# Projections and attention of a transformer block rebuilt: first norm under the weight means, four heads per attention step, ScalarE copies out of PSUM

## What was changed

The four stages become two. (1) The 48 tiles of the qkv weights are summed on ScalarE while VectorE does the first norm in the same stage; the last eight tiles stay in the on-chip memory and are rounded from there. The means of the output weights are taken during the projection, those of the down weights during the attention (8 tiles) and the up projection (24 tiles). (2) In the projection ScalarE rounds the weights in two passes and VectorE only clips them; the rotation is four VectorE operations, its result is turned by TensorE after the next row tile's matmuls, and ScalarE copies it out. v stays on chip. (3) The attention runs 16 steps of four heads: the mask is added by a matmul, one VectorE reduction takes the maxima of four heads from three PSUM banks, eight exponentials read PSUM, and ScalarE copies the turned probabilities out of PSUM before it starts the next step's exponentials. The later stages are the same, with their fences renumbered. The removed loops are those of the kernel above; of the new lines, the core:

```diff
+    mring = [PV(96 + 8 * i, 128, 2048, F32) for i in range(4)]
+    wfix = [PV(32 + 8 * i, 128, 2048, F32) for i in range(8)]
...
+    vS = PV(96, 128, 8 * D, BF16).rearrange("p (t f) -> p t f", t=8)
+    qring = [PV(128 + 8 * i, 128, 2048, F32) for i in range(3)]
+    wq2 = [PV(152 + 16 * i, 128, 8192, BF16) for i in range(2)]
...
+        for i in range(48):
+            if i < 40:
+                if i >= 4:
+                    e.wait_ge(S("mean_abs"), i - 3)
+                e.dma_start(out=mring[i % 4], in_=wq_u[8 + i]).then_inc(S("mean_ld%d" % (i % 4)), 16)
+            else:
+                e.dma_start(out=wfix[i - 40], in_=wq_u[i - 40]).then_inc(S("wfix_ld%d" % (i - 40)), 16)
...
+        for n in range(8, 48):
+            m = n - 8
+            if m >= 3:
+                e.wait_ge(S("qk_a"), n - 4)
+            e.dma_start(out=qring[m % 3], in_=wq_u[n]).then_inc(S("qw_ld%d" % (m % 3)), 16)
...
+        for i in range(96):
+            w, tc = i // NTC, i % NTC
+            if tc == 0:
+                e.wait_ge(S("qk_quant"), 4 * (w + 1))
+            if 4 <= i < 68:
+                e.wait_ge(S("qk_ev"), i - 3)
+            elif i >= 68:
+                e.wait_ge(S("v_ev"), i - 67)
+            for k in range(KD):
+                mm = e.matmul(pm[i % 4][:], actT[:, k, tc, :], wq2[w % 2][:, k * 512:(k + 1) * 512],
+                              start=k == 0, stop=k == KD - 1)
+            mm.then_inc(S("qk_mm"), 1)
+            if 1 <= i <= 64:
+                e.wait_ge(S("ropeQ"), i)
+                e.wait_ge(S("tr_cp"), ntr - 1)
+                transposes(e, ntr % 2, ropeQ[(i - 1) % 2], 4).then_inc(S("tr"), 1)
+                ntr += 1
...
+        def at_scores(u):
+            b, g = u // 4, u % 4
+            t0, t1 = 2 * b, 2 * b + 1
+            if u >= 2:
+                e.wait_ge(S("at_ev"), 2 * (u - 1))
+                n = ctx_turned(u - 2)
+                if n is not None:
...
+            sb = 3 * (u % 2)
+            e.matmul(pm[sb][:], identb, mask0.unsqueeze(1).broadcast_to([128, 4, 128]), start=True, stop=False)
+            for h in range(4):
...
+            for p in range(2):
+                e.matmul(pm[sb + 1 + p][:], identb, mask1.unsqueeze(1).broadcast_to([128, 2, 256]),
+                         start=True, stop=False)
+                for hh in range(2):
+                    h = 4 * g + 2 * p + hh
+                    mm = e.matmul(pm[sb + 1 + p][:, hh * 256:(hh + 1) * 256], qT[:, h, t1, :],
+                                  kT[:, h, t0:t0 + 2, :].rearrange("p t c -> p (t c)"), start=False, stop=hh == 1)
+            mm.then_inc(S("at_s"), 1)
...
+        def at_values(u):
+            b, g = u // 4, u % 4
+            sb = 3 * (u % 2)
+            P, PT = Pb[u % 2], PTb[u % 2]
+            t_p0, t_p1 = pm[sb].bitcast(BF16), pm[sb + 1].bitcast(BF16)
+            e.wait_ge(S("at_exp"), 8 * u + 4)
+            for h in range(4):
+                tr = e.transpose(t_p0[:, h * 128:(h + 1) * 128], P[:, h * 128:(h + 1) * 128], identb)
+            tr.then_inc(S("at_tr"), 1)
+            e.wait_ge(S("at_exp"), 8 * u + 8)
+            for h in range(8):
+                tr = e.transpose(t_p1[:, h * 128:(h + 1) * 128], P[:, 512 + h * 128:512 + (h + 1) * 128], identb)
+            tr.then_inc(S("at_tr"), 1)
+            c0, c1 = pm[sb + 2], pm[6 + u % 2]
+            e.wait_ge(S("at_cp"), 2 * u + 1)
+            for h in range(4):
+                vh = slice((4 * g + h) * 128, (4 * g + h + 1) * 128)
+                mm = e.matmul(c0[:, h * 128:(h + 1) * 128], PT[:, h * 128:(h + 1) * 128], vS[:, 2 * b, vh],
+                              start=True, stop=True)
+            mm.then_inc(S("at_pv"), 1)
+            e.wait_ge(S("at_cp"), 2 * u + 2)
...
+            mm.then_inc(S("at_pv"), 1)
...
+        at_scores(0)
+        for u in range(16):
+            if u < 15:
+                at_scores(u + 1)
+            at_values(u)
+            if ctx_turned(u) is not None:
+                turn_ctx(ctx_turned(u), u)
...
+            e.activation(out=sink, in_=src, func=AF.Abs, accum_out=msum[:, i:i + 1]).then_inc(S("mean_abs"), 1)
+
+        for i in range(48):
+            if i < 40:
+                e.wait_ge(S("mean_ld%d" % (i % 4)), 16 * (i // 4 + 1))
+                mean_unit(i, mring[i % 4], sink_s)
+                tc = i // 5
+                s1, ssq, m_, var_, al, nb, r2_, tmp, m1_, mh, c_ = lnc[tc]
...
+                        e.wait_ge(S("l1_ssq"), tc)
+                    e.activation(out=sqs, in_=x_s[tc % 2], func=AF.Square, accum_out=ssq).then_inc(S("l1_ssq"), 1)
+                elif i % 5 == 1:
...
+        def round_unit(n):
+            w, c = n // 4, n % 4
+            if n < 8:
+                src = wfix[n]
+            else:
+                m = n - 8
+                src = qring[m % 3]
+                e.wait_ge(S("qw_ld%d" % (m % 3)), 16 * (m // 3 + 1))
+                e.wait_ge(S("qk_mm"), 8 * (w - 1))
+            A(e.activation(out=src, in_=src, func=AF.Identity, scale=sw["qkv"], bias=cMAG))
+            A.wait()
+            e.activation(out=wq2[w % 2][:, c * 2048:(c + 1) * 2048], in_=src, func=AF.Identity,
+                         bias=cNMAG).then_inc(S("qk_a"), 1)
+
+        e.wait_ge(S("sw"), 1)
+        e.wait_ge(S("y_st0"), 16 * NTC // 2)
+        e.wait_ge(S("y_st1"), 16 * NTC // 2)
+        round_unit(2)
+        round_unit(3)
+        for i in range(97):
+            w, tc = i // NTC, i % NTC
+            if 1 <= i <= 64:
+                j = i - 1
+                e.wait_ge(S("tr"), TR_QK + i)
+                h0 = (j // NTC % 4) * 4
+                e.activation(out=(qT if j < 32 else kT)[:, h0:h0 + 4, j % NTC, :],
+                             in_=ptb[j % 2][:, 0:512].rearrange("p (h c) -> p h c", h=4), func=AF.Copy).then_inc(
+                                 S("tr_cp"), 1)
...
+            if w < 11 and tc in (0, 1, 3, 4):
+                round_unit(4 * (w + 1) + (0, 1, 3, 4).index(tc))
+            if w < 8 and tc >= 6:
+                n = 2 * w + tc - 6
+                e.wait_ge(S("om_ld%d" % (n % 4)), 16 * (n // 4 + 1))
+                mean_unit(48 + n, mring[n % 4], qscr)
...
+        def at_exp(u):
+            sb = 3 * (u % 2)
+            P = Pb[u % 2]
+            e.wait_ge(S("at_bias"), u + 1)
+            if u >= 2:
+                e.wait_ge(S("at_tr"), 2 * (u - 1))
+            bi, rs = biasc[u % 2], rsumc[u % 2]
+            for h in range(4):
+                e.activation(out=P[:, h * 128:(h + 1) * 128], in_=pm[sb][:, h * 128:(h + 1) * 128], func=AF.Exp,
+                             bias=bi[:, h:h + 1], scale=RSC, accum_out=rs[:, h:h + 1]).then_inc(S("at_exp"), 1)
+            for h in range(4):
+                e.activation(out=P[:, 512 + h * 256:512 + (h + 1) * 256],
+                             in_=pm[sb + 1 + h // 2][:, (h % 2) * 256:(h % 2 + 1) * 256], func=AF.Exp,
+                             bias=bi[:, 4 + h:5 + h], scale=RSC, accum_out=rs[:, 4 + h:5 + h]).then_inc(S("at_exp"), 1)
+
...
+        def at_turned(u):
+            sb = 3 * (u % 2)
+            PT = PTb[u % 2]
+            e.wait_ge(S("at_tr"), 2 * u + 1)
+            if u >= 2:
+                e.wait_ge(S("at_pv"), 2 * (u - 1))
+            e.activation(out=PT[:, 0:512], in_=pm[sb].bitcast(BF16)[:, 0:512], func=AF.Copy).then_inc(S("at_cp"), 1)
+            e.wait_ge(S("at_tr"), 2 * u + 2)
+            e.activation(out=PT[:, 512:1536], in_=pm[sb + 1].bitcast(BF16), func=AF.Copy).then_inc(S("at_cp"), 1)
+
+        at_exp(0)
+        for u in range(16):
+            at_turned(u)
+            if u < 15:
+                at_exp(u + 1)
+            if u >= 4 and u % 4 < 2:
+                ctx_round(2 * (u // 4 - 1) + u % 4)
+            if u % 2 == 0:
+                n = u // 2
+                e.wait_ge(S("am_ld%d" % (n % 2)), 16 * (n // 2 + 1))
+                mean_unit(64 + n, aring[n % 2], aring[n % 2])
...
+        def clip_unit(n):
+            w, c = n // 4, n % 4
+            dst = wq2[w % 2][:, c * 2048:(c + 1) * 2048]
+            e.wait_ge(S("qk_a"), n - 1)
+            ts(dst, dst, 1.0, -1.0, ALU.min, ALU.max).then_inc(S("qk_quant"), 1)
...
+                    e.wait_ge(S("ropeQ"), i)
+                C(tt(rA, ps4, cs, ALU.mult))
+                tt(rB, ps4, sn, ALU.mult).then_inc(S("qk_ev"), 1)
+                C.wait()
+                e.wait_ge(S("qk_ev"), i + 1)
+                if i >= 2:
+                    e.wait_ge(S("tr"), TR_QK + i - 1)
+                C(tt(rQ[i % 2][:, :, 0, :], rA[:, :, 0, :], rB[:, :, 1, :], ALU.add))
+                tt(rQ[i % 2][:, :, 1, :], rA[:, :, 1, :], rB[:, :, 0, :], ALU.add).then_inc(S("ropeQ"), 1)
+            if w < 11 and tc in (2, 3, 5, 6):
+                clip_unit(4 * (w + 1) + (2, 3, 5, 6).index(tc))
...
+        def at_max(u):
+            sb = 3 * (u % 2) * 512
+            e.wait_ge(S("at_s"), u + 1)
+            C(red(rmaxc, pall[:, sb:sb + 1536].rearrange("p (b c) -> p b c", b=12), ALU.max))
...
```

(222 more changed lines are left out.)

353 lines of the change are left out of this document (98 added, 255 removed).

## The computation

```python
def _weight_quant(w):
    scale = 1.0 / jnp.maximum(jnp.mean(jnp.abs(w)), 1e-05)
    return jnp.clip(jnp.round(w * scale), -1, 1) / scale
...
h = rmsnorm(x, attn_norm_w)                  # x is already layer-normed
qkv = bitlinear(h, qkv_w).reshape(B, S, 3, NH, HD)   # D = 2048, 16 heads of 128
...
q = apply_rope(q, cos, sin)
k = apply_rope(k, cos, sin)
...
scores = jnp.einsum('bnhqd,bnhkd->bnhqk', qb, kb) * scale   # blocks of 256 rows
scores = jnp.where(causal, jnp.finfo(scores.dtype).min, scores)
attn = jax.nn.softmax(scores, axis=-1)
ctx = jnp.einsum('bnhqk,bnhkd->bnhqd', attn, vb)
...
x1 = x + bitlinear(ctx, o_w)
```

## Baseline

| what | value |
|---|---|
| time, median of 3 | 4576.13 us (4573.28 to 4664.83) |
| profiled execution | 4583.45 us; span of its slowest core 4581.5 us |
| spans of all cores | 4552.6 to 4581.5 us |
| busy share of the span | PE 63%, PE weight load 31%, DVE 49%, ACT 28%, POOL 2% |
| chain that ended last, by engine | PE 61%, DVE 20%, DMA 9%, ACT 4% |
| HBM read, written | 518.85 MB, 37.75 MB |

### Its profile

How to read it: one execution, slowest core, us unless ns; L and a number is a source line. 1 busy time by engine, 2 the same in 40 slices (tenths; PEclk the granted TensorE clock), 3 DMA queues, 4 the chain that set the end, 5 groups by cost and what they waited for, 6 DMA issues and landing times.

```text
span 4581.5 us, 45301 instructions; the slowest of 8 cores (4552.6 to 4581.5 us)
## 1 busy us (share of the span) xinstructions
PE 2896.1 (63%) x15769; PEld 1425.1 (31%) x15769; DVE 2244.7 (49%) x3399; ACT 1283.7 (28%) x1321; POOL 75.9 (2%) x132
## 2 busy tenths in 40 slices
PE   0000035545455222263799929949999999999999
PEld 0000012212122111122344414425555555555554
DVE  0003754454533555546211177466666666665565
ACT  4543200000000111101111100036666666654443
POOL 0000000000000000000000000000000000000000
PEclk9999987878777555586899959969999999999999
DMA  7874222121121000135544416333333333344443
GB/s 249 270 257 174 84 83 72 37 74 37 37 92 65 10 10 10 46 117 177 106 78 75 72 38 211 135 131 134 134 138 135 133 138 137 131 151 164 163 166 119
DMA packets 115183, 525.97 MB, mean 115 GB/s; under 512 B 11920, under 2 KB 16400, under 8 KB 68624
## 3 DMA queue, kind: packets, MB, share of 16 engines
q1 hardware_dynamic: 98576, 464.35, 29.6%
q0 software_dynamic: 16384, 58.73, 6.1%
HBM read 518.85 MB, written 37.75 MB: 121 GB/s over the span
## 4 chain that ended last, share of the span: by engine, by line
PE 61%; DVE 20%; DMA 9%; ACT 4%; issue 4%; DVEq 1%; SPq 0%; ACTq 0%; POOLq 0%
PE pm L545 19%; PE pm L479 10%; PE pm L578 10%; PE pm L402 9%; DVE arena L768 8%; DVE arena L765 5%; PE pm L504 4%; DMA arena<-wqkvT 4%; PE pm L527 4%; DVE arena L764 3%; DMA arena<-wdn_u 3%; DVE arena L771 2%; PE pm L366 2%; ACT arena L592 2%; PE pm L457 2%
## 5 line engine op out<-in xcount | busy, mean ns | idle before, releaser
L768 DVE TENSOR_TENSOR arena<-arena 128x2048 bf16<-128x2048 bf16 (+6 forms) x912 | 1031.7, 1131 | 118.6 <-DVE arena L768 46.1
L545 PE MATMUL pm<-arena 128*128 128x512 bf16 x4096 | 906.8, 380 | 0.0
L366 PE MATMUL pm<-arena 128*128 128x128 bf16 x960 | 121.1, 287 | 798.8 <-ACT arena L630 221.1
L402 PE MATMUL pm<-arena 128*128 128x512 bf16 x1536 | 422.2, 441 | 223.8 <-DVE arena L768 223.8
L545 PEld LDWEIGHTS pm<-arena 128*128 128x128 bf16 x4096 | 395.9, 98 | 454.5 <-issue 2.5
L694 ACT ACTIVATE arena<-arena 128x2048 bf16<-128x2048 f32 x192 | 366.7, 1910 | 581.4 <-DVE arena L768 568.6
L578 PE MATMUL pm<-arena 128*128 128x512 bf16 x2048 | 452.5, 379 | 0.5 <-DVE arena L768 0.5
L479 PE MATMUL pm<-arena 128*128 128x512 bf16 x2048 | 444.1, 380 | 13.5 <-DMA arena<-wup_u 13.5
L768 DVE TENSOR_TENSOR arena<-arena,pm 128x512 f32<-128x512 f32 (+1 forms) x350 | 221.7, 682 | 375.5 <-PE pm L479 373.2
L697 ACT ACTIVATE arena<-arena 128x2048 bf16<-128x2048 f32 x192 | 366.7, 1910 | 57.1 <-PE pm L545 31.0
L366 PEld LDWEIGHTS pm<-arena 128*128 128x128 bf16 x960 | 85.2, 126 | 860.3 <-issue 858.8
(11 more groups left out here) (86 smaller groups left out, 1737.5 us busy)
## 6 DMA issues: line engine op xcount, KB each, us to landing
arena<-wgu_u SPq DMA_DIRECT2D x128, 1024.0 KB, 4.8
arena<-wdn_u SPq DMA_DIRECT2D x64, 1024.0 KB, 5.7
arena<-wpr_u SPq DMA_DIRECT2D x64, 1024.0 KB, 4.9
arena<-wqkvT SPq DMA_DIRECT2D x48, 1024.0 KB, 5.6
arena<-wqkvT SPq DMA_DIRECT2D x24, 2048.0 KB, 9.8
arena<-wup_u POOLq DMA_DIRECT2D x64, 512.0 KB, 5.1
arena<-woT SPq DMA_DIRECT2D x16, 1024.0 KB, 5.8
arena<-x SPq DMA_DIRECT2D x16, 1024.0 KB, 8.0
```

Of the source, the lines that this page charges most:

```text
L366: i = e.transpose(ptb[bank][:, j * 128:(j + 1) * 128], src[:, j * 128:(j + 1) * 128], identb)
L402: mm = e.matmul(pm[i % 4][:], actT[:, k, tc, :], wqh[k // 8][:, (k % 8) * 512:(k % 8 + 1) * 512], start=k == 0, stop=k == KD - 1)
L545: mm = e.matmul(pm[o % 5][:], kc(wqg[u % 3])[:, k, :], actT[:, k, th * 4:th * 4 + 4, :].rearrange("p t c -> p (t c)"), start=k == 0, stop= ...
L768: return e.tensor_tensor(out=out, in0=a, in1=b, op=op)
```

## Timing with the edit

Run time went down by 25.0%.

The changed kernel took 0.7499 of the time before, 95% interval 0.7478 to 0.7521. Of its four executions, with a median of 3499.12 us, two (3563.51 and 3721.12 us) had four of the eight cores at a lower granted clock and are left out of the ratio; the other two took 3429.57 and 3434.73 us.

What follows compares the result with a forecast made beforehand. The prediction held that no working engine bound the first four stages, only waits; means and norm 270, projection 390 and attention 175 us make 835 instead of 1906, about 1070 less, with later stages unchanged: 3510 us, between 3430 and 3630.

Steps and rivals of the forecast that it cites:

- the three stretches: Means with norm, projection, and attention, the first 1906 us: forecast to take 835 us in sum, about 1070 us less.
- the second wait: Projection before: 223.8 us of the wait of TensorE's matmuls end with VectorE.
- Projection forecast at 390 us: qkv projection: 1536 matmuls, turning, start and some time at the lower clock take 390 us instead of 872.
- The 333 us: Projection: 1536 matmuls at the up projection's 0.217 us each, at a full clock, take 333 us.
- the 57 us: Projection: turning, start and some time at the lower clock, on top of 333 us of matmuls, giving 390.
- That ScalarE's work would fit: Projection: ScalarE's new work there fits under the matmuls.
- Means, norm and start forecast at 270 us: First stage: 250 us for half the means with the norm under it, 20 for scale, first rounding and clip; 586 before.
- Attention forecast at 175 us: Attention: 64 steps of 7.0 us become 16 of about 10; with a tail 175 us instead of 448.
- one row of the profile before: Attention before: the turning alone waits 294.3 us, read as a wait for the exponentials before it.
- The rest forecast as unchanged: Stages behind the attention: they stay as they are, with no time added.
- ScalarE's room in the up projection: Up projection: ScalarE waits for matmuls there and has room for 24 tiles.
- The way it could have ended slower: Stage waits move rather than go: projection about 660 us, attention and means 700 each, total near 4700 us; chance 0.01.

## Afterwards

### Why the prediction was right, and where its terms were off

The forecast was 3510 us, between 3430 and 3630. With 3429.57 and 3434.73 us the kernel came out at the lower edge, about 78 us below the forecast; that the median of all four executions, 3499.12 us, lies so near to it is luck. Direction, mechanism and order of the terms held. Each of the three stretches was forecast too long, together by 88 us (835 against 746.8), and the rest came out 9 us longer than was assumed.

**The main cause** is that TensorE no longer stands still in the qkv projection, the largest part of the gain: 872.2 us became 349.4, 523 of 1153.5 us. Before, it waited 204.9 us for rotated tiles and 223.8 us for ternary weights, both from VectorE; the forecast named only the second wait. Now the turning comes one row tile later, and the next block's weights are rounded during this block. With the turning put back before the next matmuls the projection grew by 203.4 us; with the rounding put back behind the previous block by 235.3; with both by 398.1, to 747.5 us. So order alone, with the new division of work kept, accounts for about three quarters of the projection's gain. The remaining 125 us were not isolated. By the rows most of them are shorter waits (353.0 us with both orders put back, 428.7 before) and less busy time of TensorE (404.1 us with some records missing, 441.5 before). The wait between the stage's start and its first matmul, 24.1 us before (586.56 to 610.69 us), is 10.2 us now and stands in the stage ahead.

**Projection forecast at 390 us, measured 349.4.** The forecast put 57 us for turning, start and some time at the lower clock on top of 333 us, which are 1536 matmuls at the up projection's 0.217 us. The 333 us were nearly right, the matmuls being busy 344.6 us. The term that was too large was the 57 us: 16 us came on top, the turning added 3.9 us to TensorE's busy time, and the granted clock of the stretch was 1.00. Only its first matmuls were slow, 9.42 us for 32, where later row tiles take 3.62 us for 16 each (start, length, engine, count, [idle before]):
```profile
236.12 9.42 PE L394 MATMUL pm<-arena 128*128 128x512 bf16 x32 [10.21 <-DVE arena L871]
```
The granted clock of 1.00 does not show why; the cost is about 2 us. The Trainium skill's page "VectorE: DVE Perf Modes", section "The TRN2 errata", gives a matmul 6 cycles plus its columns at 2.4 GHz; for 512 columns that is 0.216 us, an estimate from the Trainium skill, with which the up projection's 0.217 us agrees. That ScalarE's work would fit was right: 259.5 us of it stood under 348.5 us of TensorE.

**Means, norm and start forecast at 270 us, measured 236.1.** Half of the means is 198 us by the profile before, and the norm of 181 us does run under them. The forecast put 250 us for both and 20 for scale, first rounding and first clip; the sums were complete at 225.3 us, and the first matmul followed 10.8 us later. The term that was too large was above all the price of the norm's own traffic on the DMA engines: they moved 304 GB/s in this stretch, 259 in the first half of the means before, at a busy share of 0.95 instead of 0.82. There was room in them that a deeper ring of loads (four buffers instead of two) used; that the ring did it is argued from the traces, no run separates it. Nor does a run split the 350 us gained here: by the rows 201 us of them are the second half of the means (198.0 to 399.0 us before), which now stands in later stages, and the other 149 the norm that runs under the first half.

**Attention forecast at 175 us, measured 161.3.** The forecast was 16 steps of about 10 us and a tail of 15. The tail was right, the step too long. The scaling of the last step's values ends at 732.5 us; up to there and behind it (bounds, length, PE, PE weight load, DVE, ACT, POOL, granted clock, DMA share, GB/s):
```profile
585.50:732.50 147.00, 83.76 (x656) 61.23 (x656) 91.34 (x160) 103.38 (x310) 0.00 (x0) 0.69 0.17 58
732.50:746.80 14.30, 3.73 (x32) 3.25 (x32) 10.70 (x16) 4.00 (x2) 0.00 (x0) 0.50 0.00 1
```
So a step took 9.2 us and the tail 14.3. The forecast added the step up from exponentials, copies, turning, values and maxima and did not say which of them overlap; that it came near is in part luck. With the next step's scores put behind this step's values, the attention took 249.3 us, 15.6 for each of 16 steps with the tail counted in. The forecast also misread one row of the profile before: of the 294.3 us that the turning waited there, 221.1 end with the exponentials, and 73.3 with ScalarE's conversion of the finished attention output. The part that gives the change its name, the copies on ScalarE, was counted as part of the step. It is no cause of the gain: with the copies on VectorE the attention took 161.5 us and the kernel 0.7499 (0.7475 to 0.7522) of the time before, the changed kernel's own ratio.

**The rest forecast as unchanged, measured 9 us longer.** ScalarE's room in the up projection was there, but the first four tiles of the down weights, 1 MB each, are now loaded from 1039.8 us on, just ahead of the first up weights, at 1040.1. The first up matmul started 12.9 us after its load was issued, 5.5 before, and waited 20.9 us instead of 13.5. That the one load slows the other is read from the traces; no run separates it.

**The way it could have ended slower** was the projection at the half clock, about 660 us, with ScalarE holding means and attention at 700 us each, a price that no row gave. Neither came: TensorE had no wait in the projection after its first matmul, the granted clock was 1.00, and means and attention took 236.1 and 161.3 us.

### What to carry to other kernels

Where an engine's idle time ends on another engine's result, look first at the order in which it gets its work: turning a tile one tile later and preparing a block's weights one block earlier took away 398 us here with no work removed. A share of busy time that is far from full on every engine was the sign of such a loop here, and its length, not any engine's load, was what to shorten. Moving an operation from one engine of a loop to another is worth measuring before it is believed: here ScalarE was spared 23.5 us of copies, waited 33.5 us longer for the maxima, and the attention was as long as before.

### What the runs showed that was not expected

VectorE copied 1,024 bf16 columns out of PSUM in 0.681 us, ScalarE in 1.026; yet the attention was equally long with either, within 0.2 us. The Trainium skill's page "VectorE: DVE Perf Modes", section "Specifications", says that ScalarE sits closer to PSUM; these copies don't show it in their times. The fixed costs of a read from PSUM in the same page of the Trainium skill, section "The TRN2 errata" (120 cycles on VectorE, 172 on ScalarE, at 0.96 and 1.2 GHz), give 0.66 us with two columns a cycle on VectorE, and 1.00 us with one on ScalarE, estimates from the Trainium skill; the measured times are 3% above both.

A low mean of the granted clock over a stretch did not mean slow matmuls. With each block's weights rounded only behind the block before, it was 0.82 in the projection, but TensorE's busy time rose only from 348.5 to 370.5 us, 6%: the mean counts the idle stretches too. From 322.1 to 342.0 us, with no matmul running, it was 0.59, and in the next 4 us, with matmuls, 0.50, the lower level. The matmuls were slow just behind such a stretch: after an idle 19.94 us the first 16 took 5.60 us, the later ones 3.62:
```profile
342.03 5.60 PE L394 MATMUL pm<-arena 128*128 128x512 bf16 x16 [19.94 <-DVE arena L874]
347.46 0.39 PE L363 MATMUL pm<-arena 128*128 128x128 bf16 x4
347.69 3.62 PE L394 MATMUL pm<-arena 128*128 128x512 bf16 x16
```
